# Folding the attention vectors of both GAT layers into their weights: padded vectors stationary, the transposed weight moving

## What was changed

The two forms of `attention_vectors` become one. The vectors are laid out on the host padded to 40 columns (0 to 7 source, 32 to 39 destination, zeros between) and are now the stationary operand; the transposed weight moves, 512 columns at a time, and the products over the heads add up in one bank: 8 products for W1, and 4 for each half of W2. The result is `wa` transposed, 40 rows. ACT copies it into memory (`staged`), PE turns it in tiles of 128 columns (`fold`), and ACT copies the turned tiles into `wa` (`folded`), 40 columns with their zeros, so the memsets of `wa` go.

The first part now stands between `products(1)` and `products(2)` of the second relational sublayer, that is ahead of the wait for DVE's mixes; the first half for W2 stands after the products, the second after the pass over the heads in `attention(0)`, and its fold after `attention(0)`. On SyncE's queue the padded vectors and W1 transposed come after block 39 instead of between 37 and 38; the three small loads of vectors at the start go, and with them the wait for `set_ok`. On DVE one more mix, the first, stands ahead of layer 0's copies of the transposed attention, and so each later place holds the mix after the one it held.

```diff
--- before.py
+++ after.py
@@ -150,8 +150,9 @@
         oT = node[:, 6168:9240].rearrange("p (c n) -> p c n", c=2 * FC)
         far = node[:, 9240:10392].rearrange("p (t n) -> p t n", t=NT)
         wa = [sb("wa0", [P, FC, 40]), sb("wa1", [P, 2 * FC, 40])]
-        ga_a = [sb("ga_a0", [P, HEADS, 2]), sb("ga_a1", [P, 2, FC, 2])]
-        aT = mixm[0:40, 4096:4480]
+        ga_a1 = sb("ga_a1", [P, FC, 40])
+        waT = [mixm[0:40, 13696:14208], mixm[0:40, 14336:15360]]
+        aT = mixm[0:40, 13696:14080]
         pick = sb("pick", [48, HEADS], F32R)
         pick2 = sb("pick2", [48, 2, HEADS])
         acols = sb("acols", [P, NT, 40])
...
@@ -377,23 +381,18 @@
             sp.dma_start(wvm, a["wvm"]).then_inc(ld_wvm, 16)
             for b in range(1, PS):
                 load_p(b)
-            sp.dma_start(ga_a[0][:], a["ga_a1"]).then_inc(ld_gaa, 16)
-
-            sp.wait_ge(set_ok, 1)
-            for e in range(2):
-                sp.dma_start(ga_a[1][e * C2:(e + 1) * C2, e], a["ga_a2"][:, e]).then_inc(ld_gaa, 16)
             sp.dma_start(gw[:], a["gw"]).then_inc(ld_l1, 16)
             sp.dma_start(rows[:, 1:3], a["rows"][1:3].partition_broadcast(P)).then_inc(ld_l1, 16)
             for b in range(PS, 10):
                 load_p(b)
             sp.dma_start(roots, a["roots"]).then_inc(ld_l1, 16)
-            for b in range(10, 38):
+            for b in range(10, 2 * PB):
                 load_p(b)
 
             sp.wait_ge(rg_mm, NT)
+            for g in range(2):
+                sp.dma_start(ga_a[g][:, :, :], a["ga_a"][:, HEADS * g:HEADS * g + HEADS // (g + 1)]).then_inc(ld_gaa, 16)
             sp.dma_start(ga_wT[0], a["ga_w1T"]).then_inc(ld_gaT[0], 16)
-            for b in range(38, 2 * PB):
-                load_p(b)
             sp.dma_start(w1b[:], a["w1b"]).then_inc(ld_l3, 16)
             sp.dma_start(bn[:], a["bn"]).then_inc(ld_l3, 16)
 
@@ -618,6 +617,8 @@
 
                 for n in range(1 if g else NT):
                     hx_out(n)
+                if g == 0:
+                    staged(2, 7)
 
                 def low(hd):
 
@@ -641,17 +642,23 @@
                     if hd + 2 < HEADS:
                         low(hd + 2)
 
-            ln_act(2)
-            act.wait_ge(set_ok, 1)
-            for g in range(2):
+            def staged(n, b):
+
+                act.wait_ge(av_mm, n + 1)
+                nc.scalar.copy((waT[0], waT[1][:, 0:F], waT[1][:, F:2 * F])[n], bank[b][0:40, :]).then_inc(av_ok, 1)
+
+            def folded(g, b):
                 act.wait_ge(wa_mm, g + 1)
                 kc = FC * (g + 1)
-                v = bank[4 + g][:, 0:kc * 16].rearrange("p (c e n) -> p c e n", c=kc, e=2)
-                for e in range(2):
-                    ins = nc.scalar.copy(wa[g][:, :, 32 * e:32 * e + 8], v[:, :, e, :])
-                ins.then_inc(wa_ok, 1)
+                nc.scalar.copy(wa[g][:], bank[b][:, 0:kc * 40].rearrange("p (c n) -> p c n", c=kc)).then_inc(wa_ok, 1)
+
+            staged(0, 4)
+            folded(0, 5)
+            ln_act(2)
+            staged(1, 6)
             hT_act(3)
             attention_act(0)
+            folded(1, 7)
             for c in range(1, 2 * FC, 2):
                 act.wait_ge(oT_mm, c + 1)
                 nc.scalar.activation(oT[:, c, :], bank[c][:, 0:N], ACT.Relu).then_inc(oT_s, 1)
@@ -782,9 +789,7 @@
                                                    in1=gx_hi[:, t, :].bitcast(F32), op0=ALU.mult,
                                                    op1=ALU.subtract).then_inc(gx_ok, 1)
 
-            for t_ in (wa[0][:], wa[1][:], ga_a[1][:], rcols[:].bitcast(F32)):
-                ins = nc.vector.memset(t_, 0.0)
-            ins.then_inc(set_ok, 1)
+            nc.vector.memset(rcols[:].bitcast(F32), 0.0)
             dve.wait_ge(consts, 1)
             nc.vector.memset(ones[:], 1.0)
             nc.vector.tensor_scalar(ident[:], iota32[:, 0:P], pidx[:, 0:1], None,
@@ -895,13 +900,14 @@
             for t in range(NT):
                 nc.vector.tensor_tensor(x[:, t, 0:F - D0], x[:, t, 0:F - D0], mean, ALU.add)
 
+            dve.wait_ge(ld_mixc, 16)
+            mix(0)
             for j in range(NT):
                 dve.wait_ge(attT_mm, j + 1)
                 nc.vector.tensor_copy(attT[:, j, :], bank[j][:, 0:N]).then_inc(attT_ok, 1)
             dve.wait_ge(ex_ok, NT)
             link(nc.vector.reciprocal(srec[:], ssum[:]))
-            dve.wait_ge(ld_mixc, 16)
-            mix(0)
+            mix(1)
             dve.wait_ge(o7_mm, 1)
             for t in range(NT):
                 ins = nc.vector.scalar_tensor_tensor(out=x[:, t, F - D0:F], in0=bank3(4, D0)[:, t, :],
@@ -909,19 +915,19 @@
                                                      op0=ALU.mult, op1=ALU.add)
             link(ins)
 
-            ln_vec(1, (1,))
-            mix(2)
+            ln_vec(1, (2,))
+            mix(3)
             hT_vec(1)
-            mix(3)
             mix(4)
+            mix(5)
             gated(0, 0)
             dve.wait_ge(ld_l1, 48)
             for t in range(NT):
                 nc.vector.tensor_tensor(x[:, t, :], x[:, t, :], rows[:, 2, :], ALU.add)
-            mix(5)
             mix(6)
+            mix(7)
             gated(0, 1)
-            for u in range(7, 36):
+            for u in range(8, 37):
                 mix(u)
             for t in range(NT):
                 dve.wait_ge(rg_mm, t + 1)
@@ -929,16 +935,16 @@
                 link(nc.vector.tensor_tensor(h[:, t, :], bank[OB[t]], rows[:, 1, :], ALU.add))
                 nc.vector.tensor_scalar(h[:, t, :], h[:, t, :], 0.0, None, ALU.max).then_inc(h2_ok, 1)
 
-            mix(36)
+            mix(37)
             hT_vec(2)
-            mix(37)
             mix(38)
+            mix(39)
             gated(1, 0)
-            mix(39)
             mix(40)
             mix(41)
+            mix(42)
             gated(1, 1)
-            for u in range(42, 60):
+            for u in range(43, 60):
                 mix(u)
             dve.wait_ge(yT_mm, 2 * REL * FC)
             for t in range(NT):
@@ -1164,23 +1170,18 @@
 
                 return ready
 
-            def attention_vectors(g):
+            def attention_vectors(g, half, b):
 
                 pe.wait_ge(ld_gaT[g], 16)
-                if g == 0:
-                    pe.wait_ge(ld_gaa, 48)
-                    v = bank[4][:, 0:FC * 16].rearrange("p (c e n) -> p c e n", c=FC, e=2)
-                    for c in range(FC):
-                        for hd in range(HEADS):
-                            ins = nc.tensor.matmul(v[:, c, :, hd], ga_wT[0][:, hd, cols(c)], ga_a[0][:, hd, :],
-                                                   start=True, stop=True)
-                else:
-                    v = bank[5][:, 0:2 * FC * 16].rearrange("p (c e n) -> p c e n", c=2 * FC, e=2)
-                    for c in range(2 * FC):
-                        for j in range(FC):
-                            ins = nc.tensor.matmul(v[:, c, :, 2 * j:2 * j + 2].rearrange("p s e -> p e s"),
-                                                   ga_wT[1][:, j, cols(c)], ga_a[1][:, :, j, :],
-                                                   start=True, stop=True)
+                pe.wait_ge(ld_gaa, 32)
+                chain(bank[b][0:40, :], [(ga_a[g][:, j, :], ga_wT[g][:, j, half * F:(half + 1) * F])
+                                         for j in range(HEADS // (g + 1))]).then_inc(av_mm, 1)
+
+            def fold(g, b):
+
+                pe.wait_ge(av_ok, 2 * g + 1)
+                for c in range(FC * (g + 1)):
+                    ins = nc.tensor.transpose(bank[b][:, 40 * c:40 * (c + 1)], waT[g][:, cols(c)], ident[0:40, 0:40])
                 ins.then_inc(wa_mm, 1)
 
             def mix_rows(b):
@@ -1227,9 +1228,6 @@
                     mix_rows(b)
 
                 pe.wait_ge(yT_ok, REL * FC * (l + 1))
-                if l == 1:
-                    attention_vectors(0)
-
                 def products(c, last=False):
                     for t in range(NT):
                         ins = chain(bank[OB[t]], [(yT[:, r * FC + c, cols(t)], w_rows(l, r, c)) for r in range(REL)],
@@ -1240,6 +1238,8 @@
                 for c in range(2):
                     pe.wait_ge(w_cp, REL * (4 * l + 2 * c + 2))
                     products(c)
+                if l == 1:
+                    attention_vectors(0, 0, 4)
                 pe.wait_ge(mix_done, 2 * BASES * (l + 1))
                 products(2)
                 products(3, True)
@@ -1347,12 +1347,13 @@
             transpose_h(2, lambda t: pe.wait_ge(h2_ok, t + 1))
             mix_rows(31)
             relational(1, range(32, 40))
-            attention_vectors(1)
+            fold(0, 5)
+            attention_vectors(1, 0, 6)
 
             def attention(g):
                 nh, kc, inT = C[g], FC * (g + 1), (oT if g else hT)
                 done = g * HEADS
-                pe.wait_ge(wa_ok, 2)
+                pe.wait_ge(wa_ok, g + 1)
```

(16 more changed lines are left out.)

5 lines of the change are left out of this document (3 added, 2 removed).

## What the kernel has to compute

```
# layer 1, for each of two sublayers
w = einsum('rb,bio->rio', att, basis)            # r = 2 relations, b = 30 bases
out = segment_sum(gate_r * x[col] @ w[r]) + x @ root + bias
# layer 2, for each of two GAT convolutions
h = (x @ W).reshape(N, heads, out_ch)
a_src = einsum('nhc,hc->nh', h, att_src)
a_dst = einsum('nhc,hc->nh', h, att_dst)
e = leaky_relu(a_src[src] + a_dst[dst], 0.2); alpha = segment softmax of e
out = segment_sum(h[src] * alpha) + bias
```

## The kernel as it stood

| | before |
|---|---|
| median of 3 runs | 719.42 us (709.03, 719.42, 721.5) |
| the profiled execution's own time | 710.26 us, span 708.5 us |
| PE busy | 638.1 us (90%), mean granted clock 0.917 |
| DVE busy | 500.8 us (71%) |
| ACT / POOL busy | 179.5 us / 197.6 us |
| read from HBM | 120.32 MB, 172 GB/s over the span |

### Profiler output for the unedited kernel

One profiled execution on the slowest core, in us unless ns is written; L12 is line 12 of the kernel. 1 busy time (PEld: TensorE's weight loads), 2 busy tenths in 40 slices (PEclk: granted clock), 3 DMA queues, 4 the chain that ended last, 5 costly groups with the idle time before them and its releaser, 6 DMA issues.

```text
span 708.5 us, 6579 instructions
## 1 busy us (share of the span) xinstructions
PE 638.1 (90%) x2158; PEld 350.4 (49%) x2158; DVE 500.8 (71%) x1125; ACT 179.5 (25%) x311; POOL 197.6 (28%) x227
## 2 busy tenths in 40 slices
PE   3999999988999699988989898399899999999895
PEld 2544356533466274733663378244355555554442
DVE  6788668899999990436655554522599999997256
ACT  2101313210032000102730362300144544444011
POOL 7910000001101000000640173013067777773000
PEclk9999798999999968879999885599899999999998
DMA  8757257599975975200320000623067787774000
GB/s 308 292 182 291 86 190 256 204 403 420 352 281 183 417 294 248 104 1 0 153 86 1 0 1 6 251 68 109 2 172 233 226 232 234 223 229 128 0 16 30
DMA packets 32103, 122.40 MB, mean 173 GB/s; under 512 B 9264, under 2 KB 13616, under 8 KB 27072
## 3 DMA queue, kind: packets, MB, share of 16 engines
q0 software_dynamic: 12352, 57.74, 24.5%
q1 hardware_dynamic: 19712, 64.17, 24.3%
HBM read 120.32 MB, written 1.57 MB: 172 GB/s over the span
## 4 chain that ended last, share of the span: by engine, by line
PE 55%; DVE 15%; issue 11%; POOL 11%; DMA 4%; ACT 3%; POOLq 0%; DVEq 0%
PE ps L1146 28%; POOL node L508 10%; PE ps L1196 9%; PE ps L1373 7%; DVE mixm L774 6%; PE ps L1281 3%; DMA mixm<-basis_p_dram 2%; DVE node L1095 2%; PE ps L1175 1%; DMA node<-nodes_scratch,idx 1%; DVE m_lo L1086 1%; PE ps L1181 1%; PE ps L1153 1%; PE ps L1475 1%; POOL mixm L495 1%
## 5 line engine op out<-in xcount | busy, mean ns | idle before, releaser
L774 DVE SCALAR_TENSOR_TENSOR mixm<-mixm,mixc 128x1024 f32<-128x1024 f32 x116 | 139.5, 1275 | 0.0
L508 POOL DMA_INDIRECT node<-nodes_scratch,idx x99 | 107.6, 1087 | 105.6 <-DMA nodes_scratch<-mixm 41.2
L1196 PE MATMUL ps<-mixm 128*128 128x512 f32 x240 | 112.3, 616 | 12.4 <-DMA mixm<-basis_p_dram 11.1
L1475 PE MATMUL ps<-w1b,node 128*128 128x512 f32 x198 | 103.8, 610 | 2.7 <-issue 2.7
L693 ACT ACTIVATE m_hi<-node 128x512 fp32r<-128x512 f32 x99 | 62.5, 632 | 125.8 <-DVE node L1095 125.6
L1196 PEld LDWEIGHTS ps<-mixm 128*128 128x128 f32 x240 | 46.3, 198 | 68.1 <-issue 49.7
L1494 PE MATMUL ps<-m_hi,oh_r 128*96 128x512 f32 x99 | 72.8, 735 | 0.8 <-DVE m_lo L1086 0.7
L1095 DVE TENSOR_TENSOR node<-node,ps 128x512 f32<-128x512 f32 x99 | 67.2, 679 | 6.5 <-PE ps L1475 5.1
L471 POOL DMA_DIRECT2D mixm<-basis_d_dram x30 | 16.6, 555 | 192.1 <-DVE mixm L774 192.1
L1086 DVE SCALAR_TENSOR_TENSOR m_lo<-node,m_hi 128x512 fp32r<-128x512 f32 x99 | 67.5, 682 | 0.0
L495 POOL TENSOR_TENSOR mats<-mats 128x1152 f32<-128x1152 f32 x10 | 26.1, 2624 | 143.6 <-ACT mats L637 143.6
(11 more groups left out here) (217 smaller groups left out, 871.3 us busy)
## 6 DMA issues: line engine op xcount, KB each, us to landing
mixm<-basis_p_dram SPq DMA_DIRECT2D x40, 768.0 KB, 6.4
mixm<-basis_d_dram POOLq DMA_DIRECT2D x30, 1024.0 KB, 8.4
node<-edge_attr_dram SPq DMA_DIRECT2D x33, 192.0 KB, 2.9
mixm<-ga_w_dram SPq DMA_DIRECT2D x2, 2048.0 KB, 12.6
mixm<-w_hh_dram SPq DMA_DIRECT2D x1, 3072.0 KB, 10.2
mixm<-w_ih_dram SPq DMA_DIRECT2D x1, 3072.0 KB, 10.6
node<-roots_dram SPq DMA_DIRECT2D x1, 2048.0 KB, 9.0
mixm<-ga_w1T_dram SPq DMA_DIRECT2D x1, 2048.0 KB, 13.0
```

The source lines that it names most:

```text
L508: nc.gpsimd.indirect_dma_start(out=got[:, q, :], out_offset=None, in_=nodes_dram, in_offset=bass.IndirectOffsetOnAxis(ap=idx[:, q // LC, q ...
L774: nc.vector.scalar_tensor_tensor(out=acc, in0=basis, scalar=scale, in1=acc, op0=ALU.mult, op1=ALU.add).then_inc(mix_done, 1)
L1196: ins = nc.tensor.matmul(bank[6 + n % 2], spread[:, b // PB, j].rearrange("p r n -> p (r n)"), ring_p[:, b % PS, m * F:(m + 1) * F], start ...
L1475: nc.tensor.matmul(bank[4 + q % 3], ea[:, q // LC, cols(q % LC)], w1b[:], start=True, stop=True).then_inc(pre_mm, 1)
```

## Measured

Change in run time: -3.7%.

| | before | changed |
|---|---|---|
| median of 5 runs | 719.42 us (709.03 to 728.43) | 692.76 us (683.55 to 696.37) |
| profiled execution | 710.26 us, span 708.5 us | 683.55 us, span 681.7 us |
| PE busy, matmul records, mean granted clock | 638.1 us, 2158, 0.917 | 614.8 us, 2074, 0.957 |
| DVE busy | 500.8 us | 500.4 us |

The ratio is 0.9628 (95% interval 0.9563 to 0.9693): faster by 3.7%. The forecast was 694 us with 679 to 706 as its range.

What follows compares the result with a forecast made beforehand. It took an unbroken chain through TensorE, with a 15.14 us hang on block 38's load, as the bound; terms summed to -20.3 us, 710.26 to 690.0, plus 4.6 gave 694.6, rounded to 694, range 679 to 706.

Steps and rivals of the forecast that it cites:

- Blocks freed, -9.7: Blocks 38 and 39 no longer queue behind W1 transposed; the eight blocks end at 246.8 instead of 256.5: -9.7 us.
- First vectors -3.2: W1's vectors: 64 records in 10.15 us become 16 records at 0.434, 6.9 us: -3.2 us.
- products -1.7: Second sublayer's 24 products, 48 records, at full clock: 22.55 us become 20.8, -1.7 us.
- Loads in time: W1 transposed lands by 255.6 against 257.2, W2 transposed by 272.7 against 275.0; PE waits for neither.
- the rival of a late load: W1 transposed shares its queue evenly and lands up to 263.5; PE stands 6.3 us, 701 us; chance 0.08.
- To `wa`, -5.6: After the sublayer's products, those on `wa` start 6.5 us after the last product instead of 12.1: -5.6 us.
- Second half of W2's vectors, +1.6: These vectors, 3.5 us, stand ahead of turning the row terms, where PE had waited 1.86 us: +1.6 us.
- The clock behind it, -1.7: Eight projection records after the row-term pause took 5.40 us, later ones 3.70; without the pause the clock may hold: -1.7 us.
- The clock in the pass: Pass over the heads: up to 5.0 us more if full clock held there; none was counted.
- the rival of a clock that falls elsewhere: Half clock costs the same 9.4 us in `attention(0)` in addition: 704 us; chance 0.13.
- My allowance of 4.6 us: Half the 9.2 us between profiled execution and median before, added to 690.0 because a median may fall near either.
- DVE's mixes would not be waited for: Before products 2 and 3: mixes end at 260.0 while the first vectors run until 264.1, so PE does not wait.

Runs made afterwards that it cites:

- the filled one: Changed kernel with product 0 between blocks 37 and 38 and W2's second-half products put one by one into waits around the pass: 695.04 us median, ratio 0.9523.
- early-place kernel: Changed kernel with the first padded vector products ahead of products 0 and 1 of the second sublayer: 702.01 us, ratio 0.9861 to the kernel before.

## Review

### Why the prediction was right

Against its steps, with the means of three traces on either side:

1. *Blocks freed, -9.7.* Measured 31.6 to 22.9: -8.7. The size was off by one us: blocks 38 and 39 took 7.9 and 9.2 us to land where I had counted block 37's 6.3, and PE waited 1.25 us for them in the changed trace. There the DMA engines were busy for 0.92 of the stretch of the blocks (217.3 to 239.9 us), and the 1 MB loads of GpSimd's queue took 8.7 us too, against 5.0 just before, so both queues were slow together; no run isolates it. The Trainium skill, "DMA: Bandwidth & Descriptors", section "Queues, rings and completion order", says that an engine takes turns between the queues that have work; the slower landing next to a 1 MB load of the other queue is in keeping with it. But block 37 of the kernel before had such a load beside it too and took 6.3, so a load alongside does not by itself account for the difference.
2. *First vectors -3.2, products -1.7.* Products stage 32.7 to 27.8: -4.9, just as summed. The rate taken from 128 columns, 0.434 us a record, held for 40.
3. *Loads in time.* W1 transposed 245.1 against a need at 250.1; no wait for W2 transposed. The large loads of this queue landed in the order of issue in all traces, so the rival of a late load did not come. Small ones did not always: in the third trace of the changed kernel `w1b`, issued behind W1 transposed, landed 0.2 us ahead of it. The kernel before has three such pairs too, outside the rows that I read (`gw`, issued 0.6 us behind `ga_a`, landed 1.0 us ahead of it, at 30.2), so the prediction was wrong that the landings of before show none.
4. *To `wa`, -5.6.* 12.0 to 6.65: -5.3.
5. *Second half of W2's vectors, +1.6.* At full clock the pass went from 23.4 (second trace of before) to 24.4: +1.0. *The clock behind it, -1.7:* 37.9 to 35.9: -2.1.
6. *The clock in the pass: I took none.* The changed kernel's passes were 24.4, 29.2 and 32.4 us, those of before 27.9, 23.4 and 24.8. Over all kernels here with wide vectors but the filled one the pass took 24.4 to 32.4 us, with narrow ones 23.4 to 27.9. The half clock in the narrow stretches went with the narrow products. A fall in the pass itself comes in either kind: in 3 of 5 traces with narrow products, for 3.4 to 10.2 us, and in 6 of 8 with wide ones, for 3.4 to 17.1 us. Whether the change makes it longer there is not shown by so few traces. With the +1.0 of step 5 the pass took back 3.3 us on average, so the rival of a clock that falls elsewhere came true in part, in the second and third trace. Whether turns count for the clock, as weighed in the prediction, no run here separates.

The sum was -20.3; the three traces give 139.7 to 122.0, -17.7. The median fell by 26.7. Part of what lies between is outside the counted stretch: the time at half clock over the span was 117, 100 and 117 us before and 59, 96 and 65 in the changed kernel, and the parts outside the counted stretch give 2.2 us less up to block 32, 3.2 less from the turning of the result to the edges, and 1.7 more behind that. So the three spans fell by 21.5 us on average, and the other 5 of the 26.7 lie in which executions were timed. The first two of these parts spread by 4 to 16 us between traces of one kernel, and no experiment tied them to the change. Whether some of it is the change's stays open. My allowance of 4.6 us for what parts the runs brought the figure to 694; that it came within 1.2 us of the median is partly luck: the counted stretch gave 2.6 us less than summed, and the parts I had not counted made up for it, and the interval of the ratio alone is 9 us wide.

That DVE's mixes would not be waited for was right, but little of the chain lies in their wait: all but 1 to 1.6 us of the chain's 7.06 is on the path. The change pays because the chain is 3 us shorter, because it keeps the clock, and because its place gives W1 transposed the 10 us to land.

### What to carry to other kernels

A large load for later use that stands in a queue ahead of small ones needed now can hold them up: with W1 transposed there the eight blocks took 32.9 us instead of 22.5. Moving it back pays only if its reader moves too: in the early-place kernel, with the old early reader, 8.1 us of it went again. Before crediting a change with a clock that holds, look where the clock fell instead, in more than one trace. And cut the span at points that both kernels have; the sums here spread by 2.5 us before and by 8.2 in the changed kernel, where whole executions of each differed by 19 to 20.

### What was not expected of the hardware

A stationary operand of 40 columns cost as much per record at 512 moving columns as one of 128: 0.441 us against 0.440 for the products behind it (7.06 us for 16, 10.57 for 24). Products with 2 or 4 moving columns kept PE busy throughout, and its weight loads too (both 10.10 of 10.10 us in the first stretch shown of the kernel before), and still the granted clock fell to half during them, in all ten narrow stretches of five traces. In the weighted sums of `attention(1)` it fell in every trace, for 27 to 51 us, with PE busy for 24.59 of 38 us in the changed kernel:

```profile
394.00:432.00 38.00, 24.59 (x94) 20.38 (x93) 16.98 (x57) 9.20 (x21) 7.92 (x4) 0.51 0.31 120
```

Nothing here tried to change that; it is the longest stretch at half clock left in each of the changed kernel's traces.
